# Value projection reordered, with four x buffers and two normalized tiles; six slots of exponentials in attention

## What was changed

The value stage is rewritten on four engines. VectorE's chain is cut into `ln_stats` and `ln_factors`: after the addition of a job of group 0 come the copies of the next tile, the factors of tile tt+2 and the statistics of tile tt+3. TensorE transposes the next tile right behind a job of group 0. ScalarE keeps two normalized tiles and takes the square root of the next tile behind each. x has four buffers, two of them in the space that `vy` fills later; the load of the second value weights waits until the fourth x tile is in. In attention `eb` has six slots instead of five, and `rs` and the small tables move to make room; `gs` and `us` are loaded at the end of the output projection, and the feed-forward layer waits for them. The feed-forward layer's own layer norm calls the same instructions in the same order.

```diff
-NEB = 5
+NEB = 6
...
-    xbuf = at("xbuf", 128, [P, 2, DM], F32)
-    xntok = at("xntok", 144, [P, DM], BF16)
+    gs_sb = at("gs_sb", 122, [P, 64], F32)
+    us_sb = at("us_sb", 122.25, [P, 64], F32)
+
+    xbuf = [at(f"xbuf{i}", (128, 136, 104, 112)[i], [P, DM], F32) for i in range(4)]
+    xntok = at("xntok", 120, [P, 2, DM], BF16)
...
-    rs = at("rs", 178, [P, 512], F32)
+    rs = at("rs", 205.25, [P, 512], F32)
...
-    def ln_vector(e, k, xb):
+    def ln_stats(e, k, xb):
+
         st, m = bnst[:, k % 2, :], mv[:, k % 2, :]
-        n = 7 * k
+        n = 5 * k
         for c in range(4):
             e.bn_stats(st[:, 6 * c:6 * c + 6], xb[:, 512 * c:512 * (c + 1)]).then_inc(s_bn, 1)
         e.wait_ge(s_bn, n + 4)
         e.bn_aggr(m[:, 0:2], st).then_inc(s_bn, 1)
+
+    def ln_factors(e, k):
+
+        m = mv[:, k % 2, :]
         e.wait_ge(s_lnstd, k + 1)
-        e.reciprocal(m[:, 3:4], m[:, 2:3]).then_inc(s_bn, 1)
-        e.wait_ge(s_bn, n + 6)
-        e.scalar_tensor_tensor(m[:, 4:5], m[:, 0:1], C_NEG1, m[:, 3:4], ALU.mult, ALU.mult).then_inc(s_bn, 1)
-
-    def ln_scalar(e, k, xb, xn_out):
+        e.reciprocal(m[:, 3:4], m[:, 2:3]).then_inc(s_fac, 1)
+        e.wait_ge(s_fac, 2 * k + 1)
+        e.scalar_tensor_tensor(m[:, 4:5], m[:, 0:1], C_NEG1, m[:, 3:4], ALU.mult, ALU.mult).then_inc(s_fac, 1)
+
+    def ln_std(e, k):
+
         m = mv[:, k % 2, :]
-        n = 7 * k
-        e.wait_ge(s_bn, n + 5)
+        e.wait_ge(s_bn, 5 * (k + 1))
         e.activation(m[:, 2:3], m[:, 1:2], AF.Sqrt, bias=C_EPS).then_inc(s_lnstd, 1)
-        e.wait_ge(s_bn, n + 7)
+
+    def ln_apply(e, k, xb, xn_out):
+
+        m = mv[:, k % 2, :]
+        e.wait_ge(s_fac, 2 * (k + 1))
         e.activation(xn_out, xb, AF.Identity, bias=m[:, 4:5], scale=m[:, 3:4]).then_inc(s_xn, 1)
 
 
@@ -269,17 +280,21 @@
         e.wait_ge(s_vc, V_OF[(og, TT - 1)] + 1)
 
     def val_tensor(e):
+        def x_transposes(tt):
+            e.wait_ge(s_xn, tt + 1)
+            for g in range(2):
+                if tt:
+                    e.wait_ge(s_tpc, 2 * tt - 1 + g)
+                for c in range(8):
+                    dc = g * 8 + c
+                    ins = e.transpose(ptp[g][:, c * P:(c + 1) * P],
+                                      xntok[:, tt % 2, dc * P:(dc + 1) * P], identb[:, :])
+                ins.then_inc(s_tp, 1)
+
         e.wait_ge(s_id, 16)
+        x_transposes(0)
         for n, (og, tt) in enumerate(V_JOBS):
             if og == 0:
-                e.wait_ge(s_xn, tt + 1)
-                for g in range(2):
-                    if tt:
-                        e.wait_ge(s_tpc, 2 * tt - 1 + g)
-                    for c in range(8):
-                        dc = g * 8 + c
-                        ins = e.transpose(ptp[g][:, c * P:(c + 1) * P], xntok[:, dc * P:(dc + 1) * P], identb[:, :])
-                    ins.then_inc(s_tp, 1)
                 e.wait_ge(s_tpc, 2 * tt + 2)
             if n >= NVB:
                 e.wait_ge(s_vc, n - NVB + 1)
@@ -289,6 +304,8 @@
                 ins = e.matmul(pa[n % NVB][:, :], xnf[:, dc, tt * P:(tt + 1) * P], wv[og % 2][:, dc, :],
                                start=(dc == 0), stop=(dc == DC - 1))
             ins.then_inc(s_v, 1)
+            if og == 0 and tt + 1 < TT:
+                x_transposes(tt + 1)
 
     def val_vector(e):
         e.memset(ones_sb[:, :], 1.0).then_inc(s_cst, 1)
@@ -296,33 +313,46 @@
             e.memset(consts[:, col:col + 1], v).then_inc(s_cst, 1)
         e.wait_ge(s_cst, 6)
 
-        def ln_tile(tt):
-            e.wait_ge(s_ldx[tt % 2], 16 * (tt // 2 + 1))
-            ln_vector(e, tt, xbuf[:, tt % 2, :])
-
-        ln_tile(0)
+        def stats(tt):
+            e.wait_ge(s_ldx[tt % 4], 16 * (tt // 4 + 1))
+            ln_stats(e, tt, xbuf[tt % 4][:, :])
+
+        def x_copies(tt):
+            for g in range(2):
+                e.wait_ge(s_tp, 2 * tt + g + 1)
+                e.tensor_copy(xnf[:, g * 8:(g + 1) * 8, tt * P:(tt + 1) * P],
+                              ptp[g][:, :].rearrange("p (c f) -> p c f", c=8)).then_inc(s_tpc, 1)
+
+        stats(0)
+        ln_factors(e, 0)
+        stats(1)
+        x_copies(0)
+        ln_factors(e, 1)
+        stats(2)
+        e.wait_ge(s_bv, 16)
         for n, (og, tt) in enumerate(V_JOBS):
-            if og == 0:
-                if tt + 1 < TT:
-                    ln_tile(tt + 1)
-                for g in range(2):
-                    e.wait_ge(s_tp, 2 * tt + g + 1)
-                    e.tensor_copy(xnf[:, g * 8:(g + 1) * 8, tt * P:(tt + 1) * P],
-                                  ptp[g][:, :].rearrange("p (c f) -> p c f", c=8)).then_inc(s_tpc, 1)
-            if n == 0:
-                e.wait_ge(s_bv, 16)
             e.wait_ge(s_v, n + 1)
             e.tensor_add(vy[:, 4 * og:4 * og + 4, tt, :],
                          pa[n % NVB][:, :].rearrange("p (c f) -> p c f", c=4),
                          bv_sb[:, og * 512:(og + 1) * 512].rearrange("p (c f) -> p c f", c=4)).then_inc(s_vc, 1)
+            if og == 0:
+                if tt + 1 < TT:
+                    x_copies(tt + 1)
+                if tt + 2 < TT:
+                    ln_factors(e, tt + 2)
+                if tt + 3 < TT:
+                    stats(tt + 3)
 
     def val_scalar(e):
         e.wait_ge(s_cst, 6)
+        ln_std(e, 0)
         for tt in range(TT):
-            e.wait_ge(s_ldx[tt % 2], 16 * (tt // 2 + 1))
-            if tt:
-                e.wait_ge(s_tp, 2 * tt)
-            ln_scalar(e, tt, xbuf[:, tt % 2, :], xntok[:, :])
+            if tt >= 2:
+                e.wait_ge(s_tp, 2 * (tt - 1))
+            e.wait_ge(s_ldx[tt % 4], 16 * (tt // 4 + 1))
+            ln_apply(e, tt, xbuf[tt % 4][:, :], xntok[:, tt % 2, :])
+            if tt + 1 < TT:
+                ln_std(e, tt + 1)
 
     def val_gpsimd(e):
         def load_wv(og):
@@ -332,6 +362,7 @@
 
         e.dma_start(identb[:, :], dident[:, :]).then_inc(s_id, 16)
         load_wv(0)
+        e.wait_ge(s_ldx[3], 16)
         load_wv(1)
         load_wqk(e, 0)
         load_wqk(e, 1)
@@ -342,17 +373,15 @@
 
     def val_sync(e):
         def load_x(tt):
-            if tt >= 2:
-                e.wait_ge(s_xn, tt - 1)
-            e.dma_start(xbuf[:, tt % 2, :], dx[tt * P:(tt + 1) * P, :]).then_inc(s_ldx[tt % 2], 16)
+            if tt >= 4:
+                e.wait_ge(s_xn, tt - 3)
+            e.dma_start(xbuf[tt % 4][:, :], dx[tt * P:(tt + 1) * P, :]).then_inc(s_ldx[tt % 4], 16)
 
         load_x(0)
         load_x(1)
         e.dma_start(bv_sb[:, :], dbv[0:1, :].broadcast_to((P, DM))).then_inc(s_bv, 16)
         e.dma_start(bqk_sb[:, :], dbqk[:, :]).then_inc(s_pre, 16)
         e.dma_start(bsw_sb[:, :], dbsw[:, :]).then_inc(s_pre, 16)
-        e.dma_start(gs_sb[:, :], dgs[:, :]).then_inc(s_pre, 16)
-        e.dma_start(us_sb[:, :], dus[:, :]).then_inc(s_pre, 16)
         for tt in range(2, TT):
             load_x(tt)
 
...
+        e.wait_ge(s_wo, 64)
+        e.dma_start(gs_sb[:, :], dgs[:, :]).then_inc(s_gus, 16)
+        e.dma_start(us_sb[:, :], dus[:, :]).then_inc(s_gus, 16)
...
-        ln_vector(e, 16 + tt, x1buf[:, tt % 2, :])
+        ln_stats(e, 16 + tt, x1buf[:, tt % 2, :])
+        ln_factors(e, 16 + tt)
...
-        ln_scalar(e, 16 + tt, x1buf[:, tt % 2, :], xn2tok[:, tt % 2, :])
+        ln_std(e, 16 + tt)
+        ln_apply(e, 16 + tt, x1buf[:, tt % 2, :], xn2tok[:, tt % 2, :])
...
     def ffn_vector(e):
+        e.wait_ge(s_gus, 32)
```

More of the change, by code:

```diff
@@ L117, in _build @@
     s_bv = sem("s_bv")
-    s_ldx = sems("s_ldx", 2)
+    s_ldx = sems("s_ldx", 4)
     s_bn = sem("s_bn")
+    s_fac = sem("s_fac")
     s_lnstd = sem("s_lnstd")
@@ L152, in _build @@
     s_ds = sem("s_ds")
+    s_gus = sem("s_gus")
     s_w = sems("s_w", NSLOT)
@@ L220, in _build @@
     bsw_sb = at("bsw_sb", 205.125, [P, 32], F32)
[L221 to L226, removed]
+    consts = at("consts", 207.25, [P, 8], F32)
+    bnst = at("bnst", 207.3125, [P, 2, 24], F32)
+    mv = at("mv", 207.5, [P, 2, 8], F32)
+    hs2c = at("hs2c", 207.5625, [P, 4], F32)
     C_EPS = consts[:, 0:1]
@@ L538, in normalize @@
                              rs[r, :]).then_inc(s_nm, 1)
-        e.wait_ge(s_pre, 64)
+        e.wait_ge(s_pre, 32)
         for gg in range(8):
```

## The computation

```python
x = x + attn(layernorm(x))
# attn: qkv = x @ Wqkv + b_qkv; q, k = rope(q), rope(k)
#       scores = q k^T / 8, causal mask, softmax; (attn @ v) @ Wout + b_out
x = x + ffn(layernorm(x))
# ffn:  h = silu(x Wg^T) * (x Wu^T); h @ Wd^T, W = (wq - 128) * scale
```

## The kernel as it stood

| | |
|---|---|
| time, median of 3 runs | 4262.0 us (4259.7 to 4268.98) |
| profiled execution | 4259.26 us, span of the slowest core 4257.7 us |
| spans of the 8 cores | 4250.3 to 4257.7 us, granted clock 0.985 to 0.989 |
| busy: PE, DVE, ACT, POOL | 4074.6, 1737.1, 1022.5, 482.6 us |
| chain that ended last | PE 92%; DMA, DVE and ACT 2% each |

### Its profile

The page is one execution under the profiler, slowest core; times in us unless marked ns, Lnnn a source line. Parts: engine busy times, 40 slices in busy tenths (PEclk is TensorE's granted clock), DMA queues, the critical chain, the costliest instruction groups (busy, mean ns, idle before and its releaser), DMA issues.

```text
span 4257.7 us, 54083 instructions; the slowest of 8 cores (4250.3 to 4257.7 us)
## 1 busy us (share of the span) xinstructions
PE 4074.6 (96%) x19552; PEld 1803.9 (42%) x19552; DVE 1737.1 (41%) x2474; ACT 1022.5 (24%) x1120; POOL 482.6 (11%) x823
## 2 busy tenths in 40 slices
PE   4699999999997999999999999999999999999999
PEld 1244333333332444444444444444444444444444
DVE  3323677776673444443014444212444212444311
ACT  1101777777774001111001111000111000111000
POOL 0000112211211001111111111111111111111110
PEclk7899999999998999999999999999999999999999
DMA  6121233333227665554566544566555466545565
GB/s 160 69 40 44 64 74 75 77 75 70 65 63 167 174 200 175 161 154 146 173 188 206 160 149 149 167 186 199 168 151 156 143 194 188 158 149 154 153 181 156
DMA packets 274050, 594.00 MB, mean 140 GB/s; under 512 B 15360, under 2 KB 15360, under 8 KB 269312
## 3 DMA queue, kind: packets, MB, share of 16 engines
q0 software_dynamic: 211856, 436.27, 35.9%
q1 hardware_dynamic: 61936, 154.27, 13.2%
HBM read 372.41 MB, written 33.55 MB: 95 GB/s over the span
## 4 chain that ended last, share of the span: by engine, by line
PE 92%; DMA 2%; DVE 2%; ACT 2%; issue 1%; SPq 0%; DVEq 0%; ACTq 0%
PE pa L823 42%; PE pa L838 21%; PE pf L390 11%; PE pa L289 6%; PE pa L671 3%; PE sAB L449 3%; PE oA L470 3%; PE oB L470 2%; ACT eb L508 2%; DVE bnst L250 1%; DMA xresb<-x 1%; DMA rs<-oc 1%; DMA xbuf<-x 1%; PE pf L671 0%; PE pa L773 0%
## 5 line engine op out<-in xcount | busy, mean ns | idle before, releaser
L823 PE MATMUL pa<-xn2f_a,wring 128*128 128x512 bf16 x4096 | 886.0, 379 | 1.0 <-DVE xresb L685 1.0
L838 PE MATMUL pa<-wring,h_sb 128*128 128x512 bf16 x4096 | 885.3, 379 | 0.0
L823 PE MATMUL pa<-xn2f_b,wring 128*128 128x512 bf16 x4096 | 885.2, 379 | 0.0
L508 ACT ACTIVATE eb<-sAB,consts 128x1024 bf16<-128x1024 f32 (+3 forms) x640 | 667.0, 1075 | 229.5 <-PE sAB L449 163.3
L933 ACT ACTIVATE sil<-gl,gs_sb 128x512 f32<-128x512 f32 x256 | 183.4, 721 | 2037.1 <-DVE gl L872 2037.0
L838 PEld LDWEIGHTS pa<-wring,h_sb 128*128 128x128 bf16 x4096 | 400.8, 98 | 482.3
L823 PEld LDWEIGHTS pa<-xn2f_b,wring 128*128 128x128 bf16 x4096 | 400.6, 98 | 482.3
L823 PEld LDWEIGHTS pa<-xn2f_a,wring 128*128 128x128 bf16 x4096 | 400.4, 98 | 482.6 <-issue 1.5
L390 PE MATMUL pf<-xnf,wqk 128*128 128x512 bf16 x2048 | 493.1, 380 | 0.0
L879 DVE TENSOR_TENSOR usb<-pa,hsr 128x512 f32<-128x512 f32 x256 | 177.1, 692 | 466.5 <-PE pa L823 466.5
L872 DVE TENSOR_TENSOR gl<-pa,hsr 128x512 f32<-128x512 f32 x256 | 176.0, 691 | 451.8 <-PE pa L823 451.8
(11 more groups left out here) (62 smaller groups left out, 2028.5 us busy)
## 6 DMA issues: line engine op xcount, KB each, us to landing
wring<-wg_t POOLq DMA_DIRECT2D x128, 1024.0 KB, 5.3
wring<-wu_t POOLq DMA_DIRECT2D x128, 1024.0 KB, 5.3
wring<-wd_t POOLq DMA_DIRECT2D x128, 1024.0 KB, 5.4
tab<-rope_t SPq DMA_DIRECT2D x64, 512.0 KB, 3.5
xbuf<-x SPq DMA_DIRECT2D x16, 1024.0 KB, 5.9
wqk<-wqk_t POOLq DMA_DIRECT2D x16, 1024.0 KB, 10.3
rs<-oc SPq DMA_DIRECT2D x128, 128.0 KB, 2.3
xresb<-x SPq DMA_DIRECT2D x64, 256.0 KB, 4.5
```

The lines of the kernel that those rows point to most:

```text
L508: e.activation(eb[:, n % NEB, :, o:512], sAB[n % 2][:, :, o:512], AF.Exp, bias=C_NEG4, scale=C_8TH).then_inc(s_ex, 1)
L823: ins = e.matmul(pa[n % NBANK][:, :], w[:, dc, j * P:(j + 1) * P], xn2f[tg % 2][:, dc, :], start=(dc == 0), stop=(dc == DC - 1))
L838: ins = e.matmul(pa[n % NBANK][:, :], h_sb[:, 8 * q8 + i, ts * P:(ts + 1) * P], w[:, i, :], start=(q8 == 0 and i == 0), stop=(q8 == 7 and ...
```

## Expected

The prediction took TensorE's waits, on VectorE's copies in the value projection and ScalarE's exponentials in attention, as the limit. 65 + 10 + 43 = 118 us; 4262 - 118 = 4144 us, range 4112 to 4180.

## Measured

Run time went down by 3.1%.

The changed kernel takes 4127.44 us (median; 4116.84 to 4147.05) against 4262.0 us (4259.7 to 4268.98) for the kernel before on the same occasion: ratio 0.9686, 95% interval 0.9638 to 0.9734. The profiled execution took 4124.3 us, its slowest core 4122.7 us; the granted clock of its eight cores is 0.995 to 0.997, before it was 0.985 to 0.989.

What follows compares the result with a forecast made beforehand.

Steps and rivals of the forecast that it cites:

- Idle time in the value stage: Value projection: of TensorE's 103 us idle in the first 300 us, mostly waiting on VectorE's copies, about 65 go.
- Clock: Value projection: with TensorE denser its clock rises sooner; of about 21 us of slow running, 10 go.
- Attention: Attention: a sixth slot lets exponentials go ahead of the values; 43 of TensorE's 54.5 us wait go.
- The rest: Everything outside the value projection and attention: stays as it was, no change in time.
- The rival: Value projection: TensorE waits for transposes ahead of nine interleaved jobs, 5.2 us each; about 4309 us; chance of slower 0.015.

## Review

### Why the prediction was right, and which term was mis-sized

The prediction was 4144 us (4112 to 4180), 118 us less than before; the kernel took 4127.44 us, and the profiled spans differ by 135.0 us. Direction, range and mechanism held; the clock was under-sized. The sum was 65 us of idle time in the value stage, 10 of clock and 43 of attention; measured were 68.6, 31.7 and 41.5, less 6.8 in the rest.

**Main cause.** Three quarters of the gain come from the value projection, which ends at 276.6 us instead of 376.9, and the largest part that was tested by itself is the order of work on VectorE. Before, VectorE worked through the next tile's statistics, with a trip to ScalarE and back, before it copied the present tile for TensorE. With the copies moved ahead of that chain and nothing else changed, the kernel took 4191.5 us (ratio 0.9782) and the stage ended at 307.8 us: 69 of 100 us. With the whole change in place and only this order turned back, the stage ended 42 us later, at 319 us, and the kernel took 4161.4 us. So the rest of the change gives 58 us without the order, and the two parts overlap.

The traces show where each part lies. The first seven tiles have one job each; from the eighth on a job of the second column group is interleaved.

| value stage, us | eighth tile's job starts | from there to the end |
|---|---|---|
| before | 116.3 | 260.6 |
| order alone | 91.0 | 216.8 |
| whole change, order turned back | 105.5 | 213.5 |
| whole change, two x buffers | 90.9 | 204.0 |
| whole change | 72.6 | 204.0 |

Until the eighth tile the order alone gives 25 us and the rest without it 11; from there on they give 44 and 47, of 57 in all. So in the interleaved tiles either of them removes most of the wait, and in the early ones the order is needed. The code says why: before, VectorE begins the next tile's statistics only behind the addition of the second job, and in the changed kernel behind that of the first, so that the second job runs meanwhile and covers most of them. The early tiles have no second job.

**Idle time in the value stage: predicted 65 us, measured 68.6.** Of 103.2 us of TensorE's idle time 34.6 stay: 16.1 us until the first normalized tile is there, 8.9 us for the first weights, and 9.5 us for the copies in the first seven tiles, 1.4 us each, where 1 to 2 had been estimated. The prediction left about 20 us before the first job and 10 more for loads that hold early tiles. Up to the end of the first job TensorE waited 25.0 us (16.1 and 8.9; before the change 15.3 and 5.3), and no later tile waited for a load. So the sum is close partly by luck: the two misses offset each other in part. The loads of x held nothing up, although a load of x did get slower (median 12.4 us from issue to landing, 5.9 before): with four buffers it is issued early enough. With two buffers VectorE waited 35.7 us for x instead of 19.9, and the stage ended 18 us later. Holding the second value weights back, on the other hand, changed the time by nothing measurable (ratio 0.9683 without it, 0.9686 with it).

**Clock: predicted 10 us, measured 31.7. This is the step that failed.** The prediction read the clock of 0.80 over the first 200 us, found 21 us of slow running there, and took half of it. But a mean clock of 0.8 is a mix of 2.4 GHz and 1.2 GHz: a job of 16 matmuls took 3.63 us at full speed and up to 6.5 us in the kernel before. A mean over time weighs idle time like busy time, and here it also counts the first 24 us as full speed, where no change is recorded yet. What counts is the busy time of the same 1280 instructions: 273.7 us before, 242.0 after. The single matmuls in the traces agree: from one of 512 columns to the next it takes 0.216 us at 2.4 GHz and 0.427 us at 1.2 GHz. As an estimate from such lengths, about 31 us of slow running lay in the first 200 us of the kernel before and 4 us in the next 100, and 5 us stay in the changed kernel. So the 21 us were too few, and almost all of the slow running went, not half. That the clock follows TensorE's own idleness, and is no effect of the transfers, shows in the run in which only the gaps were filled with unread matmuls: with the transfers full in both, the clock rose to 2.4 GHz at 33.5 us, under the first unread matmuls, and the kernel before was at 0.50 from 30 to 40 us, where TensorE waited for most of the time (3.3 us busy). With more work the stage ended 17.9 us earlier, at 359 us. So one removed microsecond of waiting was worth 1.46 us here: 68.6 us of idle time took 31.7 us of slow running with it. The Trainium skill, page "TensorE: Matmul & The Clock Gate", section "What's actually happening", says that a gate sets the array's clock by how busy TensorE has been recently; these runs agree, with 0.93 instead of 0.82 from 60 us on once the gaps are filled.

**Attention: predicted 43 us, measured 41.5.** ScalarE waited 63.4 us for the values' matmuls to free one of five slots, and TensorE 54.5 us for the exponentials that came late for it. This happened where filling matmuls stand ahead of the values, as here in the chain of waits of the kernel before: filling (`pf`), the values (`oB`), the exponential that waited for their slot, the scores that waited for it.

```profile
820.73 1.40 PE pf L390 x6
822.34 0.23 PE oB L470
822.66 1.21 ACT eb L508
824.00 0.39 PE sAB L449 x2
```

With six slots alone, in a kernel whose value stage was as before, the stretch from the first to the last query and key projection went from 905.6 to 863.6 us and TensorE's wait to 14.8 us; the whole change has 864.1 and 15.2. The parts add up.

**The rest: predicted 0, measured 6.8 us longer.** The output stage is 5.4 us longer, and the feed-forward layer 1.4. In the output stage VectorE waits 103.1 us for the residual tiles' loads, 87.8 before. The other traces show this as scatter between executions: the four kernels in which the loads of `gs` and `us` stand at the old place take 294.0 to 300.1 us for the output stage, the four with these loads at its end 293.2 to 299.4. The 1.4 us appear in no other trace: the last stage takes 2681.0 to 2681.5 us in all seven.

**The rival** was that TensorE, which issues in order, would stand at the next tile's transposes ahead of nine interleaved jobs. It did not: in those tiles the transposes follow the job at once, and the chain of waits there has only TensorE in it, 7.8 us a tile (0.89 us of transposes and 6.91 us of two jobs). The normalized tile is ready each time; TensorE waits for it only at the first tile. That the statistics' lead of two tiles is what makes it so was not tested by itself.

**What stays open.** The order alone leaves 31 us of the stage's gain to the rest of the change. Taking the two extra x buffers away costs 18 of them. The other 13 us lie wholly in the interleaved tiles: the order alone and the whole change with two x buffers start the eighth tile's job at the same time (91.0 and 90.9 us). An interleaved tile takes 9.4 us in the one and 7.8 us in the other. That fits the early transposes, but these and the second normalized tile were not run apart.

### What to carry to other kernels

On an in-order engine that both feeds the bottleneck and prepares its next input, issue what the bottleneck waits for first, and split the preparation at its round trips to other engines so that each piece is started a step early (here the order was tested by itself, the split was not). When TensorE's waits go away, count its slow running as part of the gain: compare busy time for the same instructions at either clock, not the mean clock. A ring of buffers is too short where the producer's wait names the consumer and the consumer's wait names the producer, as the exponentials and the values did here.

### What the runs showed that was not expected

The kernel before got faster by more work: 208 unread matmuls in the value stage's gaps, about 45 us of TensorE time at 0.216 us each, shortened the median span from 4255.2 us (the 24 cores of the kernel before whose clock was not lowered as described next) to 4234.7 us (44 such cores with the matmuls added).

The value stage of unchanged code ended at 376.9 us in one run and at 394.7 us in another on a different occasion. In the second the clock stood at 0.81 with TensorE busy all the time, from 240 to 310 us on the core shown, then rose to 1.00. This is no mix of the two levels: the median matmul of this stage is recorded with 435 ns, between 379 at 2.4 GHz and 631 at 1.2. On that occasion 48 of 72 cores of the kernel before were about 18 us longer at a lower mean clock, 4 of 48 with the unread matmuls, and none of 56 in the two kernels with the value stage's code changed. What decides it is not known; the changed kernel's profile has no such stretch in this stage.

```profile
260.00:270.00 10.00, 10.00 (x39) 4.13 (x38) 2.08 (x3) 0.00 (x0) 0.00 (x0) 0.81 0.07 14
...
310.00:320.00 10.00, 10.00 (x44) 4.32 (x43) 2.08 (x3) 0.00 (x0) 0.00 (x0) 0.90 0.00 0
320.00:340.00 20.00, 20.00 (x94) 9.10 (x93) 3.78 (x6) 0.00 (x0) 0.00 (x0) 1.00 0.00 1
```
